# A decoder layer on eight cores: the split of the first expert weights moved behind the bias rows of x1, the norm's last step as a plain tensor_scalar, and a new order of the instructions

## The chip, the cores and the metric

The kernel runs on the 8 cores of one Trainium2 chip. Each core takes 4 of the 32 batches and shares nothing with the others. A core has TensorE (PE in the profile), VectorE (DVE), ScalarE (ACT), GpSimd (POOL) and SyncE (SP), which here issues every transfer. The time is that of the slowest core, in microseconds. Before the change three runs took 148.81, 149.10 and 149.27 us: a median of 149.1 us.

## The reference

For each batch, x has 112 rows of 256 channels and the context 375 rows:

```python
x = layernorm(x + self_attention(x))       # causal, 16 heads of 16, keys and values from a latent of 64
x = layernorm(x + cross_attention(x, ctx)) # 16 heads, 375 keys, scores + bias by distance and head
x = layernorm(x + experts(x))              # router over 8 experts of 256 x 256, the best two, weighted

def layernorm(x):                          # over the 256 channels
    return (x - mean(x)) / sqrt(var(x) + 1e-5)
```

The self-attention's keys and values come from `gelu(x @ Wkd + bkd)`, whose two halves are added and multiplied by `Wku`. The cross-attention's scores are `q k / 4 - slope(head) * distance`. Everything is float32.

## The kernel before

Each engine runs one list of steps, written out by hand as tuples such as `(turned_self, 1, 3)`; the first number is the batch, the others are the strip, quad, chunk or pair. An engine goes through its list strictly in order. Between engines there are semaphores: a step waits for a count and adds to another. The order of the work is thus set by the five lists, and by `BANKS`, a table that gives each matmul result one of the eight PSUM banks. `take` makes TensorE wait until the last holder of that bank has been read. `TAKEN_SELF` and `TAKEN_CROSS` say for each copy of turned probabilities out of PSUM whether ScalarE (`a`) or VectorE (`v`) makes it.

Self-attention of a batch runs as follows. `scores_self` (TensorE, L462) writes the scores of four strips into four banks. `max_self` (VectorE, L912) adds the causal mask and takes the maximum, four instructions a strip. `lower_self` (GpSimd, L1176) subtracts the maximum, `exps_self` (ScalarE, L712) takes the exponential, `turned_self` (TensorE, L474) transposes, `take_self` copies to SBUF (ScalarE L677, VectorE L921), and `weighted_self` (L485) multiplies by the values. `out_self_turned`, `att_self` (VectorE L929 and L932), `att_self_turned` and `out_self` (TensorE, L390) follow. `residual_self` (VectorE, L958) adds x and calls `moments`: L938, L940 and L942. GpSimd raises the variance to the power of minus one half (L1159, `norm_self` there), and `norm_self` on VectorE writes `x1` in `layernorm` (L947):

```python
dve.wait_ge(s[f"rstd{n}"], b + 1)
return nc.vector.scalar_tensor_tensor(out=dst[:], in0=y[:], scalar=mv[n - 1][:, 0:1], ...
```

`x1` then goes two ways: `bias_x1` (GpSimd, L1197) adds the bias row for the residual of the cross-attention, and `x1_turned` (TensorE, L378) transposes it for `queries_cross`, whose results `queries_cross` on VectorE (L891), `queries_hi` on ScalarE and `queries_parts` on GpSimd (L1186) prepare.

The matmuls of cross keys, cross values, cross scores and experts use operands split in two parts, hi and lo, and three products each. The context is split by `ctx_hi` (ScalarE) and `ctx_rest` (GpSimd, L1180). The expert weights come from HBM in four stages; `weights(k)` on ScalarE (L674) copies the hi part and `weights(k)` on GpSimd (L1153) subtracts it for the lo part:

```python
nc.gpsimd.tensor_tensor(weights_parts(1, k), w_stage[k % 2][:], weights_parts(0, k).bitcast(F32), ALU.subtract)
```

Cross-attention goes the same way as self-attention: `scores_cross` (L546), `max_cross` (VectorE, L975), `exps_cross` (L775), `turned_cross` (L557), `take_cross` (ScalarE L677, VectorE L989), `weighted_cross` (L570), and at last `experts_pair` (TensorE L397, VectorE L1066). At the start of the program TensorE runs nine matmuls over ones (`warm_up`, L406) until the first inputs are there, then `latent(0)`, then three more such matmuls (`fill`, L414), and then `queries_self(0)`, which needs the weights `wq`.

Of the kernel before, what the change touches and what calls it, by code (L numbers as in the profile page):

```python
# [14 lines left out]
ALL_BATCH, T, C = 32, 112, 256  # L15
# [32 lines left out]
    ("moe", 1, 1): 1, ("moe", 1, 2): 5, ("moe", 1, 3): 1, ("moe", 2, 0): 5, ("moe", 2, 1): 1, ("moe", 2, 2): 5,
    ("moe", 2, 3): 6, ("moe", 3, 0): 5, ("moe", 3, 1): 1, ("moe", 3, 2): 4, ("moe", 3, 3): 6, ("ot", 0): 0,
    ("ot", 1): 4, ("ot", 2): 1, ("ot", 3): 6, ("otr_s", 0): 5, ("otr_s", 1): 4, ("otr_s", 2): 7, ("otr_s", 3): 5,  # L50
    ("otr_x", 0): 0, ("otr_x", 1): 0, ("otr_x", 2): 2, ("otr_x", 3): 6, ("ps", 0): 2, ("ps", 1): 4, ("ps", 2): 1,
# [1264 lines left out]
```

## Time and profile before

| | |
|---|---|
| median of the timed runs | 149.1 us (148.81 to 149.27) |
| time of the profiled execution | 149.71 us |
| its span, first to last instruction, slowest core (core 5) | 147.9 us |
| spans of the eight cores | 145.4 to 147.9 us |
| TensorE busy | 135.1 us (91%) |
| VectorE busy | 117.3 us (79%) |
| ScalarE busy | 97.6 us (66%) |
| GpSimd busy | 57.8 us (39%) |

The busy times are those of the slowest core. An engine's share is a mean over the whole span: the first few microseconds wait for transfers, the middle has every engine at work, and the last seven have no matmuls at all. A row of the timeline gives the start, the duration, the engine, the line and operation, what is written and read, how many instructions were merged, and in brackets how long the engine had been idle and who ended that. "POOL L1153 TENSOR_TENSOR wexp_lo<-w_stage,wexp_hi" is the GpSimd half of `weights(k)`.

### The profile page before, as it was taken

The page shows a single profiled execution, that of the slowest core. Times are in us where ns is not written, and L with a number is a line of the kernel's source. Part 1 is how long each engine was busy: PE and PEld are TensorE (multiplying, and loading weights), DVE is VectorE, ACT ScalarE, POOL GpSimd, SP SyncE. Part 2 cuts the span into 40 slices and gives each one's busy share as a digit, 9 for nine tenths or more (in the row PEclk, how much of TensorE's full clock was granted, in tenths as well). Part 3 has the DMA queues.
Part 4 walks back from the last instruction along what each step waited for, and adds up shares of the span by engine and source line. Part 5 has one row for each costly group of instructions (what it writes and reads, how often), then busy time and mean ns, then how long its engine had stood idle before and what let it go on. Part 6 is the DMA issues. An engine that isn't in the chain of part 4 may idle for free.

```text
span 147.9 us, 4302 instructions; the slowest of 8 cores (145.4 to 147.9 us)
## 1 busy us (share of the span) xinstructions
PE 135.1 (91%) x1516; PEld 109.0 (74%) x1516; DVE 117.3 (79%) x471; ACT 97.6 (66%) x218; POOL 57.8 (39%) x77
## 2 busy tenths in 40 slices
PE   6699989987899999999999999999999999999910
PEld 2398879965688978788888779777887787777700
DVE  1025889589869999988997997869996987898992
ACT  4013967983599998999999899978785735102000
POOL 8301957689652854196472300011321111120501
PEclk9969999999999999999999999999999999999995
DMA  5899229000340005113000000000000001001011
GB/s 87 135 333 302 79 50 250 19 0 2 105 176 0 7 0 175 75 21 127 0 7 0 4 2 0 4 0 4 2 0 4 0 4 31 0 0 33 0 31 31
DMA packets 4532, 7.78 MB, mean 53 GB/s; under 512 B 576, under 2 KB 3504, under 8 KB 4512
## 3 DMA queue, kind: packets, MB, share of 16 engines
q1 hardware_dynamic: 4512, 7.51, 18.6%
q8 instruction: 12, 0.20, 0.5%
q14 instruction: 8, 0.07, 0.2%
HBM read 7.05 MB, written 0.46 MB: 51 GB/s over the span
## 4 chain that ended last, share of the span: by engine, by line
PE 71%; issue 10%; DVE 7%; DMA 4%; ACT 3%; POOL 2%; SPq 1%; POOLq 0%; DVEq 0%
PE bank L397 18%; PE bank L557 15%; PE bank L390 8%; PE bank L570 8%; PE bank L546 8%; PE bank L474 4%; DMA wq<-in_w_queries_dram 4%; PE bank L462 2%; PE bank L378 2%; PE bank L384 2%; PE bank L485 2%; DVE probs_s L912 2%; ACT L712 1%; PE bank L451 1%; DVE q_x L891 1%
## 5 line engine op out<-in xcount | busy, mean ns | idle before, releaser
L775 ACT ACTIVATE probs_x<-probs_x,nmax_x 112x375 f32<-112x375 f32 x64 | 36.4, 606 | 1.7 <-DVE nmax_x L975 1.5
L975 DVE CUSTOM_DVE_ANT_0 probs_x<-bank,distance_sb 112x375 f32<-112x375 f32 x64 | 32.2, 544 | 3.6 <-PE bank L546 3.2
L557 PE MATMUL bank<-eye_sb,probs_x 112*128 112x112 f32 (+1 forms) x192 | 28.3, 269 | 0.1
L557 PEld LDWEIGHTS bank<-eye_sb,probs_x 112*128 112x128 f32 (+1 forms) x192 | 21.7, 155 | 5.8 <-issue 3.6
L1159 POOL TENSOR_TENSOR rstd<-veps,minus_half 112x1 f32<-112x1 f32 x12 | 6.6, 552 | 43.3 <-DVE veps L942 43.1
L677 ACT ACTIVATE probsT_x<-bank 128x448 f32<-128x448 f32 (+1 forms) x32 | 17.3, 540 | 7.3 <-PE bank L557 7.3
L1176 POOL TENSOR_TENSOR probs_s<-probs_s,nmax_s 112x448 f32<-112x448 f32 x16 | 14.5, 934 | 14.4 <-DVE nmax_s L912 14.4
L397 PE MATMUL bank<-wexp_hi,x2T_lo 128*112 128x512 f32 x32 | 13.6, 425 | 0.0
L912 DVE CUSTOM_DVE_ANT_0 probs_s<-bank,causal_sb 112x112 f32<-112x112 f32 x64 | 12.9, 269 | 0.7 <-PE bank L462 0.7
L397 PE MATMUL bank<-wexp_lo,x2T_hi 128*112 128x512 f32 x32 | 12.6, 394 | 0.0
L397 PE MATMUL bank<-wexp_hi,x2T_hi 128*112 128x512 f32 x32 | 12.6, 392 | 0.0
L570 PE MATMUL bank<-probsT_x,v_x 128*32 128x112 f32 (+1 forms) x384 | 12.3, 263 | 0.0
L1153 POOL TENSOR_TENSOR wexp_lo<-w_stage,wexp_hi 128x1024 fp32r<-128x1024 f32 x4 | 9.6, 2388 | 6.0 <-ACT wexp_hi L674 6.0
L989 DVE COPY probsT_x<-bank 128x448 f32<-128x448 f32 (+1 forms) x16 | 10.0, 623 | 2.1 <-PE bank L557 1.9
L570 PEld LDWEIGHTS bank<-probsT_x,v_x 128*32 128x32 f32 (+1 forms) x384 | 8.7, 110 | 2.8 <-issue 1.6
L1066 DVE SCALAR_TENSOR_TENSOR acc<-bank,coefficients,acc 112x256 f32<-112x256 f32 x20 | 8.8, 479 | 2.4 <-PE bank L397 2.3
L874 DVE SCALAR_TENSOR_TENSOR q_s<-bank,columns_sb 128x224 f32<-128x224 f32 (+1 forms) x6 | 2.9, 524 | 9.8 <-PE bank L390 9.8
L474 PE MATMUL bank<-eye_sb,probs_s 112*112 112x112 f32 x64 | 8.6, 264 | 0.8 <-ACT probs_s L712 0.5
L712 ACT ACTIVATE probs_s<-probs_s 112x448 f32<-112x448 f32 x16 | 9.0, 583 | 0.4 <-POOL probs_s L1176 0.2
L474 PEld LDWEIGHTS bank<-eye_sb,probs_s 112*112 112x112 f32 x64 | 6.4, 133 | 2.8 <-issue 1.9
L1180 POOL TENSOR_TENSOR ctxT_lo<-ctx_sb,ctxT_hi 128x752 fp32r<-128x752 f32 x4 | 7.2, 1792 | 2.2 <-ACT ctxT_hi L677 2.2
L397 PE MATMUL bank<-xwkv_hi,ctxT_lo 128*128 128x256 f32 (+1 forms) x24 | 7.8, 326 | 0.0
(131 smaller groups left out, 323.7 us busy)
## 6 DMA issues: line engine op xcount, KB each, us to landing
w_stage<-in_w_staged_dram SPq DMA_DIRECT2D x4, 512.0 KB, 4.4
ctx_sb<-in_ctx_turned_dram SPq DMA_DIRECT2D x4, 375.0 KB, 4.3
w_outs_sb<-in_w_outs_dram SPq DMA_DIRECT2D x1, 768.0 KB, 10.5
w_stage<-in_w_kv_dram SPq DMA_DIRECT2D x1, 512.0 KB, 7.3
x_in<-in_x_dram SPq DMA_DIRECT2D x4, 112.0 KB, 4.2
out_dram<-y SPq DMA_DIRECT2D x4, 112.0 KB, 1.8
wq<-in_w_queries_dram SPq DMA_DIRECT2D x1, 256.0 KB, 6.1
wku<-in_w_keys_dram SPq DMA_DIRECT2D x2, 128.0 KB, 6.2
```

Source lines behind the costliest of these rows:

```text
L390: mm = pe.matmul(dst, lhsT(g), rhs(g), start=(g == 0), stop=(g == HALF - 1))
L397: mm = pe.matmul(dst, lhsT(l, g), rhs(r, g), start=(g == 0 and l == 1), stop=(g == HALF - 1 and l + r == 0))
L474: mm = pe.transpose(dst[0:T, j * T:(j + 1) * T], probs_s[r][:, j * T:(j + 1) * T], eye_f[0:T, 0:T])
L546: mm = pe.matmul(dst[r][0:T, 0:EVEN_KEYS], q_parts[b % 2][a][row:row + STRIP, head, m, :], k_parts[b % 2][c][row:row + STRIP, m, :], start ...
L557: mm = pe.transpose(dst[0:kn, r * T:(r + 1) * T], probs_x[quad % 3][:, r, k0:k0 + kn], eye_f[0:T, 0:T])
L570: mm = pe.matmul(held["ot", b][row:row + STRIP, j * T:(j + 1) * T], v_x[b % 2][0:kn, c, m * HEADS // 2 + 2 * r + head, :], probsT_x[quad % ...
L677: return nc.scalar.activation(dst, src, ACT.Copy)
L712: nc.scalar.activation(probs_s[r][:], probs_s[r][:], ACT.Exp, scale=-1.0)\
L775: nc.scalar.activation(probs_x[quad % 3][:, r, :], probs_x[quad % 3][:, r, :], ACT.Exp, bias=nmax_x[:, quad % 3, r:r + 1], scale=-1.0).the ...
L912: last = nc.vector.tensor_tensor_reduce(out=probs_s[r][:, j * T:(j + 1) * T], in0=held["ss", b, r][0:T, j * T:(j + 1) * T], in1=causal_sb[ ...
L975: nc.vector.tensor_tensor_reduce(out=probs_x[quad % 3][:, r, :], in0=held["sx", b, j, r][0:T, 0:KEYS], in1=distance_sb[:], scale=-SLOPES[h ...
L1176: nc.gpsimd.tensor_tensor(lowered, lowered, least, ALU.subtract).then_inc(s["lowered_s_sb"], 1)
```

## The change

There are four parts. `layernorm` on VectorE, used twelve times, becomes a `tensor_scalar` with two scalar columns in place of a `scalar_tensor_tensor` that reads `rstd` as a broadcast tensor. The lists of TensorE, ScalarE, VectorE and GpSimd are new; SyncE's list is as it was. `fill` no longer stands in TensorE's list. `BANKS`, `TAKEN_SELF` and `TAKEN_CROSS` are new; VectorE makes 9 of the 16 self copies (7 before) and 16 of the 48 cross copies (16 before). Line numbers after `BANKS` are one or two lower.

```diff
 BANKS = {
-    ("wo_x", 1): 4, ("wo_x", 2): 7, ("wo_x", 3): 6, ("x1T", 0): 1, ("x1T", 1): 6, ("x1T", 2): 7, ("x1T", 3): 3,
+    ("wo_x", 1): 7, ("wo_x", 2): 5, ("wo_x", 3): 4, ("x1T", 0): 4, ("x1T", 1): 0, ("x1T", 2): 4, ("x1T", 3): 0,
...
-TAKEN_SELF = "vvvvaaavvaaavaaa"
-TAKEN_CROSS = "aaavavavvvvavvvaavaaavvaaavvvaaaaaaaavaaaaaaaaaa"
+TAKEN_SELF = "vvvvvvaaavaavava"
+TAKEN_CROSS = "avavavaavavaaavvaavavaavvvvavvaaaaaaavaaaaaaaaaa"
...
             def layernorm(n, dst, y, b):
                 dve.wait_ge(s[f"rstd{n}"], b + 1)
-                return nc.vector.scalar_tensor_tensor(out=dst[:], in0=y[:], scalar=mv[n - 1][:, 0:1],
-                                                      in1=rstd[n - 1][:, 0:1].broadcast_to([T, C]),
-                                                      op0=ALU.subtract, op1=ALU.mult)
+                return nc.vector.tensor_scalar(dst[:], y[:], mv[n - 1][:, 0:1], rstd[n - 1][:, 0:1],
+                                               ALU.subtract, ALU.mult)
...
-                (latent, 0), (fill, 3), (queries_self, 0), (keys_self, 0), (queries_self, 1), (latent, 1),
+                (latent, 0), (queries_self, 0), (keys_self, 0), (queries_self, 1), (latent, 1), (scores_self, 0),
...
-                (lower_self, 1, 3), (norm_self, 0), (weights, 0), (bias_x1, 0), (lower_self, 2, 0),
+                (lower_self, 1, 3), (norm_self, 0), (bias_x1, 0), (ctx_rest, 1), (lower_self, 2, 0),
```

GpSimd, from the first norm to the second, before. L1159 is `norm_self`, L1153 `weights`, L1197 `bias_x1`, L1176 `lower_self`, L1180 `ctx_rest`, L1186 `queries_parts`, L1193 `bias_x`:

```order
L1159 TENSOR_TENSOR rstd<-veps,minus_half 112x1
L1153 TENSOR_TENSOR wexp_lo<-w_stage,wexp_hi 128x2x512
L1197 TENSOR_TENSOR x_in<-x,bias_rows_sb 112x256
L1176 TENSOR_TENSOR probs_s<-probs_s,nmax_s 112x448 x2
L1180 TENSOR_TENSOR ctxT_lo<-ctx_sb,ctxT_hi 128x752
L1186 TENSOR_TENSOR q_x_lo<-q_x,q_x_hi 128x448
```

And now, from the first norm to the bias rows of the second batch (all line numbers one lower):

```order
L1158 TENSOR_TENSOR rstd<-veps,minus_half 112x1
L1196 TENSOR_TENSOR x_in<-x,bias_rows_sb 112x256
L1179 TENSOR_TENSOR ctxT_lo<-ctx_sb,ctxT_hi 128x752
L1175 TENSOR_TENSOR probs_s<-probs_s,nmax_s 112x448 x3
L1185 TENSOR_TENSOR q_x_lo<-q_x,q_x_hi 128x448
L1175 TENSOR_TENSOR probs_s<-probs_s,nmax_s 112x448
L1192 TENSOR_TENSOR x_in<-x_in,bias_rows_sb 112x256
L1152 TENSOR_TENSOR wexp_lo<-w_stage,wexp_hi 128x2x512
L1158 TENSOR_TENSOR rstd<-veps,minus_half 112x1
L1175 TENSOR_TENSOR probs_s<-probs_s,nmax_s 112x448 x4
L1152 TENSOR_TENSOR wexp_lo<-w_stage,wexp_hi 128x2x512
L1196 TENSOR_TENSOR x_in<-x,bias_rows_sb 112x256
```

The first split went from directly behind the first norm to directly ahead of the second. The second split, which stood behind the third norm, now stands between the second norm and that batch's bias rows.

TensorE after the third batch's `scores_self` (L462) before; L485 is `weighted_self(1)`, L451 `values_self(3)`, L378 with `x` is `x1_turned(0)`, L384 `out_self_turned(1)`, L390 `queries_cross(0)`:

```order
L462 MATMUL bank<-k_s,q_s 112x112 [waits attT_s_sb,nmax_s_sb,y1_sb,o_s_sb,ks_sb,qs_sb]
L485 MATMUL bank<-probsT_s,v_s 32x112 [waits vs_sb,taken_s_dve,taken_s_act]
L451 MATMUL bank<-wku,latT 112x256 [waits taken_s_act,lat_sb]
L378 MATMUL bank<-eye_sb,x 128x112 [waits nmax_s_sb,x1_sb,eye_loaded]
L384 MATMUL bank<-eye_sb,o_s 112x128 [waits o_s_sb]
L390 MATMUL bank<-x1T,w_outs_sb 128x112 [waits x1T_sb]
```

And now:

```order
L462 MATMUL bank<-k_s,q_s 112x112 [waits kx_parts,attT_s_sb,taken_s_act,nmax_s_sb,ks_sb,qs_sb]
L378 MATMUL bank<-eye_sb,x 128x112 [waits o_s_sb,x1_sb,eye_loaded]
L485 MATMUL bank<-probsT_s,v_s 32x112 [waits vs_sb,taken_s_act,taken_s_dve]
L390 MATMUL bank<-x1T,w_outs_sb 128x112 [waits nmax_s_sb,x1T_sb]
L451 MATMUL bank<-wku,latT 112x256 [waits o_s_sb,lat_sb]
L384 MATMUL bank<-eye_sb,o_s 112x128 [waits nmax_s_sb,o_s_sb]
```

`x1_turned(0)` moved ahead of `weighted_self(1)`, and its bank is freed by a copy of `o_s`, no longer by a `max_self`.

## Rows read from the trace of the kernel before

**Rows 1.** The page, busy time of each engine on the slowest core.
```profile
PE 135.1 (91%) x1516; PEld 109.0 (74%) x1516; DVE 117.3 (79%) x471; ACT 97.6 (66%) x218; POOL 57.8 (39%) x77
```

**Rows 2.** Stretches of core 5: busy us (instructions) by engine, clock, DMA share, GB/s.
```profile
15.00:20.00 5.00, 4.44 (x29) 3.65 (x28) 3.94 (x22) 4.97 (x12) 5.00 (x6) 1.00 0.20 54
30.00:40.00 10.00, 7.89 (x104) 5.91 (x103) 9.62 (x45) 5.75 (x13) 8.37 (x8) 1.00 0.07 15
45.00:50.00 5.00, 5.00 (x92) 4.69 (x85) 5.00 (x41) 5.00 (x12) 2.91 (x4) 1.00 0.00 2
40.00:130.00 90.00, 89.91 (x1135) 73.27 (x1134) 78.31 (x299) 74.24 (x166) 30.22 (x37) 1.00 0.09 29
```

**Rows 3.** Timeline of core 5, GpSimd and VectorE around the first norm.
```profile
29.86 0.56 POOL L1159 TENSOR_TENSOR rstd<-veps,minus_half 112x1 f32<-112x1 f32 x1 [1.60 <-DVE veps L942]
30.39 2.37 POOL L1153 TENSOR_TENSOR wexp_lo<-w_stage,wexp_hi 128x1024 fp32r<-128x1024 f32 x1
...
30.82 2.21 DVE L947 SCALAR_TENSOR_TENSOR x<-y,mv,rstd 112x256 f32<-112x256 f32 x1
...
44.38 0.48 DVE L947 SCALAR_TENSOR_TENSOR x<-y,mv,rstd 112x256 f32<-112x256 f32 x1
```

**Rows 4.** Timeline of core 5, TensorE: two of its waits between 30 and 40 us.
```profile
33.96 0.38 PE L378 MATMUL bank<-eye_sb,x 112*128 112x112 f32 x2 [1.21 <-DVE nmax_s L912]
...
37.31 1.09 PE L390 MATMUL bank<-w_outs_sb,attT_s 128*112 128x256 f32 x4 [0.40 <-ACT attT_s L685]
```

**Rows 5.** Timeline of core 5, GpSimd and VectorE, 44 to 52 us.
```profile
47.77 3.61 POOL L1176 TENSOR_TENSOR probs_s<-probs_s,nmax_s 112x448 f32<-112x448 f32 x4 [2.09 <-DVE nmax_s L912]
...
44.94 0.55 DVE L975 CUSTOM_DVE_ANT_0 probs_x<-bank,distance_sb 112x375 f32<-112x375 f32 x1
...
46.82 0.28 DVE L912 CUSTOM_DVE_ANT_0 probs_s<-bank,causal_sb 112x112 f32<-112x112 f32 x1
...
49.94 0.25 DVE L929 RECIPROCAL rsum_s<-bank 112x16 f32<-112x16 f32 x1
...
51.13 0.61 DVE L921 COPY probsT_s<-bank 112x448 f32<-112x448 f32 x1
51.66 0.60 DVE L899 SCALAR_TENSOR_TENSOR k_x_lo<-bank,columns_sb,k_x_hi 128x376 fp32r<-128x376 f32 x1
52.18 1.29 DVE L891 TENSOR_SCALAR q_x<-bank,columns_sb 128x112 f32<-128x112 f32 x4
```

**Rows 6.** Start of core 5 with a stretch, then of core 4, then of core 2.
```profile
4.72 0.69 PE L390 MATMUL bank<-xT,columns_sb 128*128 128x112 f32 x4
5.25 0.73 PE L414 MATMUL bank<-x1T 128*128 128x448 bf16 x3
7.76 1.55 PE L390 MATMUL bank<-xT,wq 128*128 128x112 f32 x8 [1.78 <-DMA wq<-in_w_queries_dram]
...
12.25 1.05 PE L462 MATMUL bank<-k_s,q_s 32*112 32x112 f32 x32
...
9.00:10.00 1.00, 1.00 (x7) 1.00 (x7) 0.56 (x2) 0.00 (x0) 0.00 (x0) 0.50 0.89 295
...
6.61 0.59 PE L390 MATMUL bank<-xT,wq 128*128 128x112 f32 x3 [0.93 <-DMA wq<-in_w_queries_dram]
...
7.01 1.15 PE L390 MATMUL bank<-xT,wq 128*128 128x112 f32 x8
...
9.87 1.05 PE L462 MATMUL bank<-k_s,q_s 32*112 32x112 f32 x32
```

**Rows 7.** Spans and mean granted clock by core.
```profile
core 0: 145.8 us, clock 0.993
...
core 5: 147.9 us, clock 0.978
```

**Rows 8.** Timeline of core 5, near the end.
```profile
130.41 0.48 DVE L1059 TENSOR_SCALAR acc<-bank,coefficients 112x256 f32<-112x256 f32 x1
...
133.38 0.20 PEld L378 LDWEIGHTS bank<-eye_sb,x 112*128 112x128 f32 x2 [0.56 <-DVE x L947]
```

More of the change, by code:

```diff
@@ L48 @@
[L48 to L51, printed above, removed]
[31 rows of a table removed]
-    ("vx", 3, 2): 0, ("wo_s", 0): 1, ("wo_s", 1): 4, ("wo_s", 2): 1, ("wo_s", 3): 0, ("wo_x", 0): 3,
@@ L620, in _ @@
-                (turned_self, 1, 0), (values_cross, 0, 2), (turned_self, 1, 1), (out_self, 0), (keys_cross, 0, 1),
-                (turned_self, 1, 2), (turned_self, 1, 3), (scores_self, 2), (weighted_self, 1), (values_self, 3),
-                (x1_turned, 0), (out_self_turned, 1), (queries_cross, 0), (att_self_turned, 1),
-                (turned_self, 2, 0), (out_self, 1), (turned_self, 2, 1), (values_cross, 1, 0), (keys_cross, 1, 0),
-                (scores_cross, 0, 0), (turned_self, 2, 2), (values_cross, 1, 1), (turned_self, 2, 3),
@@ L625, in _ @@
-                (values_cross, 1, 2), (scores_cross, 0, 1), (weighted_self, 2), (scores_self, 3),
-                (turned_cross, 0, 0, 0), (out_self_turned, 2), (keys_cross, 1, 1), (turned_cross, 0, 0, 1),
-                (x1_turned, 1), (turned_cross, 0, 0, 2), (turned_self, 3, 0), (turned_cross, 0, 1, 0),
-                (queries_cross, 1), (att_self_turned, 2), (scores_cross, 0, 2), (turned_cross, 0, 1, 1),
-                (turned_self, 3, 1), (out_self, 2), (turned_cross, 0, 1, 2), (weighted_cross, 0, 0),
@@ new lines, in _ @@
+                (values_cross, 0, 1), (keys_cross, 0, 0), (att_self_turned, 0), (turned_self, 1, 0),
+                (values_cross, 0, 2), (turned_self, 1, 1), (out_self, 0), (turned_self, 1, 2), (keys_cross, 0, 1),
+                (turned_self, 1, 3), (scores_self, 2), (x1_turned, 0), (weighted_self, 1), (queries_cross, 0),
+                (values_self, 3), (out_self_turned, 1), (values_cross, 1, 0), (turned_self, 2, 0),
+                (att_self_turned, 1), (keys_cross, 1, 0), (turned_self, 2, 1), (scores_cross, 0, 0),
@@ new lines, in _ @@
+                (turned_self, 2, 2), (out_self, 1), (turned_self, 2, 3), (scores_self, 3), (keys_cross, 1, 1),
+                (turned_cross, 0, 0, 0), (weighted_self, 2), (turned_cross, 0, 0, 1), (values_cross, 1, 1),
+                (scores_cross, 0, 1), (turned_cross, 0, 0, 2), (turned_self, 3, 0), (values_cross, 1, 2),
+                (weighted_cross, 0, 0), (scores_cross, 0, 2), (turned_self, 3, 1), (out_self_turned, 2),
+                (x1_turned, 1), (turned_self, 3, 2), (turned_cross, 0, 1, 0), (queries_cross, 1),
@@ L816, in _ @@
-                (take_self, 1, 1), (exps_self, 1, 2), (exps_self, 1, 3), (weights, 0), (take_self, 1, 2),
-                (keys_cross, 0, 1), (ctx_hi, 1), (out_self, 1), (values_self, 3), (x1_turned, 0),
-                (exps_self, 2, 0), (att_self_turned, 1), (exps_self, 2, 1), (queries_hi, 0), (take_self, 2, 1),
-                (values_cross, 1, 0), (exps_self, 2, 2), (keys_cross, 1, 0), (exps_self, 2, 3), (take_self, 2, 2),
-                (exps_cross, 0, 0, 0), (values_cross, 1, 1), (take_self, 2, 3), (exps_cross, 0, 0, 1),
@@ L851, in _ @@
[L851 to L855 removed]
+                (keys_cross, 0, 0), (att_self_turned, 0), (values_cross, 0, 2), (exps_self, 1, 2), (weights, 0),
@@ new lines, in _ @@
+                (take_self, 1, 2), (exps_self, 1, 3), (keys_cross, 0, 1), (ctx_hi, 1), (take_self, 1, 3),
+                (x1_turned, 0), (out_self, 1), (exps_self, 2, 0), (values_self, 3), (queries_hi, 0),
+                (exps_self, 2, 1), (take_self, 2, 0), (att_self_turned, 1), (exps_self, 2, 2), (keys_cross, 1, 0),
+                (exps_self, 2, 3), (values_cross, 1, 0), (take_self, 2, 2), (exps_cross, 0, 0, 0),
+                (exps_cross, 0, 0, 1), (take_self, 2, 3), (exps_cross, 0, 0, 2), (exps_cross, 0, 0, 3),
@@ new lines, in _ @@
+                (weights, 1), (take_cross, 0, 0, 0), (keys_cross, 1, 1), (out_self, 2), (exps_self, 3, 0),
+                (exps_self, 3, 1), (values_cross, 1, 1), (exps_self, 3, 2), (take_cross, 0, 0, 2),
+                (exps_self, 3, 3), (exps_cross, 0, 1, 0), (exps_cross, 0, 1, 1), (exps_cross, 0, 1, 2),
+                (values_cross, 1, 2), (exps_cross, 0, 1, 3), (take_self, 3, 1), (x1_turned, 1),
+                (exps_cross, 0, 2, 0), (exps_cross, 0, 2, 1), (ctx_hi, 2), (take_self, 3, 3),
@@ L1094, in _ @@
                 (take_self, 0, 3), (kv_rest,), (max_self, 1, 0), (max_self, 1, 1), (max_self, 1, 2), (att_self, 0),
-                (max_self, 1, 3), (keys_parts, 0, 0), (residual_self, 0), (take_self, 1, 3), (norm_self, 0),
-                (max_self, 2, 0), (max_self, 2, 1), (max_self, 2, 2), (att_self, 1), (max_self, 2, 3),
-                (queries_cross, 0), (keys_parts, 0, 1), (take_self, 2, 0), (residual_self, 1),
+                (max_self, 1, 3), (take_self, 1, 0), (keys_parts, 0, 0), (take_self, 1, 1), (residual_self, 0),
@@ L1098, in _ @@
+                (norm_self, 0), (keys_parts, 0, 1), (max_self, 2, 0), (max_self, 2, 1), (max_self, 2, 2),
+                (queries_cross, 0), (att_self, 1), (max_self, 2, 3), (take_self, 2, 1), (keys_parts, 1, 0),
                 (max_cross, 0, 0, 0), (max_cross, 0, 0, 1), (max_cross, 0, 0, 2), (max_cross, 0, 0, 3),
-                (keys_parts, 1, 0), (norm_self, 1), (max_cross, 0, 1, 0), (max_cross, 0, 1, 1),
-                (max_cross, 0, 1, 2), (max_cross, 0, 1, 3), (max_self, 3, 0), (max_self, 3, 1), (max_self, 3, 2),
@@ L1101, in _ @@
-                (max_self, 3, 3), (att_self, 2), (take_cross, 0, 1, 0), (take_self, 3, 0), (keys_parts, 1, 1),
-                (queries_cross, 1), (max_cross, 0, 2, 0), (max_cross, 0, 2, 1), (max_cross, 0, 2, 2),
-                (max_cross, 0, 2, 3), (take_cross, 0, 1, 2), (residual_self, 2), (max_cross, 0, 3, 0),
-                (max_cross, 0, 3, 1), (max_cross, 0, 3, 2), (max_cross, 0, 3, 3), (norm_self, 2),
-                (keys_parts, 2, 0), (take_cross, 0, 2, 1), (max_cross, 1, 0, 0), (take_cross, 0, 2, 2),
@@ L1126, in _ @@
-                (norm_cross, 2), (residual_experts, 0), (x2_rest, 2), (norm_experts, 0), (experts_pair, 1, 0),
+                (residual_self, 1), (max_self, 3, 0), (max_self, 3, 1), (max_self, 3, 2), (max_self, 3, 3),
+                (take_cross, 0, 0, 1), (keys_parts, 1, 1), (max_cross, 0, 1, 0), (max_cross, 0, 1, 1),
+                (max_cross, 0, 1, 2), (max_cross, 0, 1, 3), (take_self, 3, 0), (norm_self, 1),
+                (max_cross, 0, 2, 0), (max_cross, 0, 2, 1), (att_self, 2), (take_self, 3, 2),
@@ new lines, in _ @@
+                (take_cross, 0, 1, 0), (max_cross, 0, 2, 2), (queries_cross, 1), (max_cross, 0, 2, 3),
+                (take_cross, 0, 1, 2), (max_cross, 0, 3, 0), (max_cross, 0, 3, 1), (max_cross, 0, 3, 2),
+                (max_cross, 0, 3, 3), (residual_self, 2), (max_cross, 1, 0, 0), (max_cross, 1, 0, 1),
+                (max_cross, 1, 0, 2), (max_cross, 1, 0, 3), (take_cross, 0, 2, 2), (keys_parts, 2, 0),
+                (att_self, 3), (norm_self, 2), (take_cross, 0, 3, 1), (keys_parts, 2, 1), (max_cross, 1, 1, 0),
```

208 lines of the change are left out of this document (103 added, 105 removed), and 62 rows, old and new, of the table BANKS.

## The prediction, made before the result was known

> **What bounds the kernel now.** I read the busy shares first [rows 1]: TensorE 91%, VectorE 79%, ScalarE 66%. TensorE is the candidate, and the question is where its missing 9% lie. The table by stretch [rows 2] answers it. TensorE is idle for 5.00 - 4.44 = 0.56 us between 15 and 20, for 10.00 - 7.89 = 2.11 between 30 and 40, and for 0.09 in the 90 us from 40 to 130. The rest is the start and the last 7 us without matmuls. So whatever TensorE waits in the first 40 us is added to the end one for one. Core 5 shows this against core 2: its self scores start 12.25 - 9.87 = 2.38 us later [rows 6], and its span of 147.9 is 2.1 above core 0's 145.8 [rows 7].
>
> The reader should then ask why TensorE stops at 32.75. The row says that it waited 1.21 us for a `max_self` of VectorE [rows 4]. VectorE had no idle time there, but one of its instructions is odd: `norm_self(0)` took 2.21 us, while the same instruction takes 0.48 at 44.38 [rows 3]. It began 0.43 us after GpSimd's `weights(0)` (30.39 to 32.76) and ended at 33.03, just behind it. It was held for 2.21 - 0.48 = 1.73 us. Behind it in VectorE's list stood `max_self(2,0)`, and that frees the bank of `x1_turned(0)`; everything after, `queries_cross`, `keys_parts`, `att_self(1)`, came 1.73 us late too, which gives among others the wait of 0.40 for `attT_s` [rows 4]. All 8 cores show the long instruction at this place.
>
> The Trainium skill has the rule (SBUF — State Buffer, "Who interferes with whom"): a VectorE instruction with two inputs in SBUF contends with a GpSimd instruction that reads SBUF, and whoever starts first blocks the other for its whole length. The row agrees: it ended 0.27 us behind the split. The same section counts a plain `tensor_scalar` among the operations that can contend when both operands are in SBUF. By that rule the new form alone removes no stall, and the order has to.
>
> **The split moves.** `weights(0)` leaves the gap between `rstd` and `bias_x1(0)`. GpSimd's next item is then `bias_x1(0)`, which waits for the norm's result, so nothing of GpSimd can run beside `norm_self(0)`. VectorE gets back 1.73 us, and `norm_self(0)` also stands directly behind `residual_self(0)`. It should start at about 30.45, as `rstd` ends at 29.86 + 0.56 = 30.42 [rows 3], and end by 30.9 in place of 33.03. `x1_turned(0)` now comes straight behind `scores_self(2)` and its bank waits for nothing on VectorE. So the 2.11 us of TensorE's idle time between 30 and 40 go: -2.11.
>
> The new place of the split, ahead of the second norm, lies beside `max_cross(0,0)` and `residual_self(1)`. These read one operand from PSUM. Rows 5 show GpSimd's `lower_self` from 47.77 to 51.38 beside `max_self` instructions that keep their 0.28. I cost this at nothing. The expert weights are first needed beyond 100 us, and the transfers keep their list, so later splits delay nothing.
>
> `weights(1)` is moved between `norm_self(1)` and `bias_x1(1)`, where it could hit VectorE's `norm_self(1)`. Count both lists from the end of `max_self(3,0)`. GpSimd: four `lower_self` 3.61 and a split 2.37 [rows 3, 5], 5.98 us. VectorE: 12 `max_self` parts at (49.94 - 46.82)/16 = 0.195, 2.34; a copy 0.53, `keys_parts` 0.52, four `max_cross` 46.82 - 44.94 = 1.88, a copy 0.53 [rows 5]: 5.80 us. The norm would meet the last 0.2 us of the split. Bounds: 0 when VectorE is held up elsewhere, and 1.9 (2.37 - 0.5) when GpSimd is late by a whole split. I take 0.2 on VectorE and nothing on TensorE, as `x1_turned(1)` stands several steps behind its neighbours.
>
> **The new lists.** ScalarE now does `weights(0)`, some 1.05 us, ahead of `exps_self(1,3)` and `take_self(1,2)`. By my count `exps_self(1,3)` ends near 30.0, and TensorE, done with `keys_cross(0,1)` at 29.7, waits for it: +0.3. VectorE takes two self copies more, 2 x 0.53 = 1.1 us, against 1.73 returned. Between 45 and 50 us VectorE and ScalarE are both busy for all of 5.00 us [rows 2], so this stretch decides whether the gain is kept. The tightest spot is `scores_cross(0,2)`: it needs banks that `max_cross(0,1)` frees. Counting on with the durations above, TensorE arrives at 47.6 and VectorE frees the last at 48.05: a wait of 0.45. The count is no better than a few tenths, so it lies between 0 and 0.45, and I take the middle: +0.2. Bounds for all new waits of the lists together, against the 0.5 taken: 0, and 2.5 if VectorE arrives two microseconds later than counted.
>
> **The fill goes.** The three matmuls take 0.73 us, but core 5 waits for `wq` until 7.76 anyway [rows 6]: nothing by themselves. They cover idle time, though. Core 5 was idle for 1.78 us, and its clock fell to 0.50, the 1.2 GHz level [rows 6]; core 4 was idle for 0.93 and kept 2.4 GHz. Without the fill core 5 is idle from 5.41 to 7.76, 2.35 us, and core 4 about 1.5. The price of a fall is read from the step from the first query matmul to the self scores: 12.25 - 7.76 = 4.49 us on core 5, 9.87 - 7.01 = 2.86 on core 2, so 1.63. The slowest core has paid it already, and a core of 145.8 that falls comes to 147.4, below 147.9. For the slowest core of the profiled execution I take 0. Bounds: 0 and +1.6.
>
> **The norm's form.** Twelve instructions of 0.48. The nearest row is a `tensor_scalar` of the same size out of PSUM, 0.48 [rows 8], so I take no saving. It cannot be below nothing or above 0.48 - 0.15, the size of a one-column `tensor_scalar`. Two of them lie on the path: the wait of 0.56 of the weight load for `x` at 133.38 [rows 8] and the last norm. That is 0 to -0.6. The Trainium skill (VectorE: DVE Perf Modes, "Mode 2×_2P — use both read ports for one tensor") says that a float32 `tensor_scalar` from SBUF to SBUF yields two elements a cycle; by that each would lose some 0.13 us, an estimate from its clock, and the two on the path some 0.3 together.
>
> **Sum.** -2.11 (the stall) + 0.3 + 0.2 (the new lists) + 0 (the fill) + 0 (the form) = -1.6 us. The profiled execution took 149.71 with a span of 147.9, so 1.81 us lie around the span, and it was 0.6 slower than the median of 149.1. From 149.71 the sum gives 148.1; from the median, 147.5. I forecast 147.5 us.
>
> **Rivals.**
> - *The fill's cover was needed.* Cores that kept their clock now fall as well. For: every core waits for `wq`, and 1.78 idle was enough. Against: the slowest core had fallen. The median run's slowest span was some 147.3; with a core that is late by 0.6 and falls too it spans 147.9 to 148.9, which is 149.7 to 150.7 with what lies around it, less 1.6: 148.1 to 149.1. Chance 0.18, of which 0.13 below 148.65.
> - *The stall goes and others take its place.* VectorE's two copies more and ScalarE's earlier `weights(1)` eat the 1.6 us between 40 and 60, where neither has idle time: about 149.1. Chance 0.12.
> - *VectorE's list starves TensorE.* `residual_self(1)` now stands ahead of `max_self(3)` and `max_cross(0,1)`. It needs `out_self(1)`; if that is late, the whole list is, and TensorE stands at `scores_cross(0,2)`. It decides from 1.6 us of lateness beyond what is counted; with 2.1 to 3 us, 149.6 to 150.5. For: 45 to 50 us is full. Against: by my count VectorE is some 3 us of work ahead of before there. Chance 0.12.
> - *More than the stall.* The banks let TensorE lose the 0.56 between 15 and 20 us too, and the short norm counts: 147.5 - 0.5 - 0.5 = 146.5. Chance 0.08.
>
> The forecast has 0.50. What a measurement here can tell from no change is about 0.3%, 0.45 us. Faster: 0.50 + 0.13 + 0.08 = 0.71; the same 0.05 + 0.12 = 0.17; slower 0.12. The range from 146.4 to 149.2 leaves out the third rival and little else.
>
> **What would show it.** `norm_self(0)` near 0.5 us or less on all cores; TensorE idle below 0.6 us between 28 and 40; `norm_self(1)` below 0.7. The fill's part is in the clock between 5 and 12 us: if more than two cores show 0.50 there, the first rival has a hand in it. If TensorE has an idle microsecond ahead of `scores_cross(0,2)`, or ScalarE's exponentials are waited for after 42 us, the second or third is right. The prediction is wrong if `norm_self(0)` is short and the span has not shrunk by a microsecond.

## The result, and the profile after

The changed kernel takes 146.7 us (146.50 and 146.88) where the kernel before took 149.1 us beside it. The ratio is 0.984, with a 95% interval of 0.981 to 0.988. That is 2.4 us less, where 1.6 were forecast, and inside the range. Executions in which the cores of a die ran at a lower granted clock throughout, two here, are left out of every time below.

| profiled execution | before | after |
|---|---|---|
| its time | 149.71 us | 146.50 us |
| span of the slowest core | 147.9 (core 5) | 144.7 (core 1) |
| spans of the eight cores | 145.4 to 147.9 | 141.9 to 144.7 |
| TensorE busy | 91% | 93% |
| VectorE busy | 79% | 80% |

The first look is at the busy shares of the page, which answer [rows 1]:

```profile
PE 134.8 (93%) x1513; PEld 110.0 (76%) x1513; DVE 115.9 (80%) x473; ACT 96.5 (67%) x216; POOL 57.8 (40%) x77
```

TensorE's busy time is nearly the same, 134.8 against 135.1. The time went from what lies between.

**The stall is gone.** The instructions of the norm's line (min, median and max in ns, first and last start), on core 1, to be set against the 2.21 us of [rows 3]:

```profile
L946 DVE TENSOR_SCALAR x<-y,mv,rstd x8: 404/413/502, 29.6 to 129.8; 112x256 f32<-112x256 f32 x8
```

None took longer than 0.50 us, here and on the other seven cores. GpSimd and VectorE around the second norm, core 1:

```profile
38.47 2.38 POOL L1152 TENSOR_TENSOR wexp_lo<-w_stage,wexp_hi 128x1024 fp32r<-128x1024 f32 x1
...
42.84 3.61 POOL L1175 TENSOR_TENSOR probs_s<-probs_s,nmax_s 112x448 f32<-112x448 f32 x4 [0.31 <-DVE nmax_s L911]
46.41 2.41 POOL L1152 TENSOR_TENSOR wexp_lo<-w_stage,wexp_hi 128x1024 fp32r<-128x1024 f32 x1
...
48.47 0.50 DVE L946 TENSOR_SCALAR x<-y,mv,rstd 112x256 f32<-112x256 f32 x1
```

`weights(1)` ended at 46.41 + 2.41 = 48.82 and `norm_self(1)` met its tail, from 48.47. It took 0.50 where its like take 0.41: it lost 0.1 us. It did not wait for the end of the split and then run its whole length.

**One core, before and after.** The slowest cores mix the change with the clock, so I compare core 2, whose steps are short from the first queries on in both profiles. Its span went from 145.8 to 142.2, by 3.6 us. Busy time in three stretches (TensorE, its weight loads, VectorE, ScalarE, GpSimd, then clock, DMA share, GB/s), the kernel before:

```profile
10.00:28.00 18.00, 17.35 (x198) 15.40 (x198) 13.76 (x79) 14.46 (x31) 11.49 (x13) 1.00 0.61 160
28.00:40.00 12.00, 9.87 (x123) 7.53 (x123) 10.05 (x47) 7.37 (x16) 10.25 (x10) 1.00 0.29 74
40.00:139.00 99.00, 98.72 (x1162) 79.34 (x1160) 88.26 (x333) 73.41 (x168) 31.24 (x41) 1.00 0.08 22
```

The kernel after:

```profile
10.00:28.00 18.00, 17.39 (x182) 15.14 (x178) 14.80 (x81) 14.28 (x30) 11.67 (x13) 0.95 0.58 160
28.00:40.00 12.00, 11.94 (x168) 10.12 (x164) 10.45 (x61) 10.06 (x22) 10.74 (x10) 1.00 0.30 89
40.00:136.00 96.00, 95.44 (x1116) 77.09 (x1114) 85.45 (x321) 69.42 (x160) 30.42 (x40) 1.00 0.07 21
```

Between 28 and 40 us the idle time went from 2.13 to 0.06. By landmarks, one step at a time: `scores_self(0)` starts 0.66 us earlier (9.87 to 9.21). `scores_self(2)` is only 0.15 earlier (27.93 to 27.78), so 0.51 were lost in between. `values_cross(2,1)` is 2.95 earlier (70.14 to 67.19), so 2.80 were won. The last expert matmul ends 3.44 earlier, 0.49 more, and the tail after it gives 0.15. The sum is -0.66 + 0.51 - 2.80 - 0.49 - 0.15 = -3.6.

The 0.51 are not all the lists' doing. Core 2's granted clock was 0.81 from 15 to 19 us, and from `scores_self(1)` to the start of `out_self(0)` it lost 0.25 us, though these steps stand in the same order in both lists; it took 7.23 for them, where core 7, with a clock of 1.00, took 6.97 and core 2 before 6.98. From `out_self(0)` to `scores_self(2)` it lost 0.34, and that is the new order; ahead of `scores_self(1)` it had won 0.08. `scores_self(1)` before, then after:

```profile
18.20 1.05 PE L462 MATMUL bank<-k_s,q_s 32*112 32x112 f32 x32
...
17.46 1.23 PE L462 MATMUL bank<-k_s,q_s 32*112 32x112 f32 x32
```

**All eight cores.** In both TensorE lists the same steps stand ahead of `scores_self(0)`, `(1)` and `(2)`, but for the fill, so the distances between their starts can be compared on every core (us, lowest to highest core):

| | before | after |
|---|---|---|
| start of `scores_self(0)` | 9.64 to 12.25 | 9.21 to 11.43 |
| from there to `scores_self(1)` | 8.17 to 8.49 | 8.17 to 8.46 |
| from there to `scores_self(2)` | 9.72 to 9.79 | 10.06 to 11.08 |
| from there to the end of the span | 117.7 to 118.0 | 114.3 to 114.5 |

Behind `scores_self(2)` every core won about 3.5 us. Between `scores_self(1)` and `(2)` every core lost, from 0.3 to 1.3 us.

**Why 2.80 and not 2.11.** The idle time in brackets is counted from the modelled end of the step in front, but a step that isn't followed by a stall overlaps with the next one. TensorE of core 2 before, around its stalls:

```profile
29.82 0.69 PE L451 MATMUL bank<-wku,latT 128*112 128x256 f32 x2
31.73 0.38 PE L378 MATMUL bank<-eye_sb,x 112*128 112x112 f32 x2 [1.23 <-DVE nmax_s L912]
...
34.13 0.55 PE L474 MATMUL bank<-eye_sb,probs_s 112*112 112x112 f32 x4
35.08 1.09 PE L390 MATMUL bank<-w_outs_sb,attT_s 128*112 128x256 f32 x4 [0.40 <-ACT attT_s L685]
36.42 0.56 PE L474 MATMUL bank<-eye_sb,probs_s 112*112 112x112 f32 x4 [0.25 <-DVE k_x_lo L899]
```

The same steps on core 2 after:

```profile
30.99 0.60 PE L451 MATMUL bank<-wku,latT 128*112 128x256 f32 x2
31.42 0.60 PE L384 MATMUL bank<-eye_sb,o_s 128*112 128x128 f32 x4
...
36.14 1.03 PE L390 MATMUL bank<-w_outs_sb,attT_s 128*112 128x256 f32 x4
37.00 0.55 PE L474 MATMUL bank<-eye_sb,probs_s 112*112 112x112 f32 x4
37.48 0.76 PE L462 MATMUL bank<-k_s,q_s 32*112 32x112 f32 x20
```

From `values_self(3)` (L451) to the next step are 31.42 - 30.99 = 0.43 us with no stall. Before they were 31.73 - 29.82 = 1.91. The stall shown as 1.23 thus cost 1.91 - 0.43 = 1.48. `out_self` (L390): 0.86 from start to start now, 1.34 before, so the 0.25 shown cost 0.48. The 0.40 shown cost 0.95 - 0.48 = 0.47. With the wait of 0.15 in the same stretch, worth 0.28 in this way, the four of them shown as 2.03 cost 2.71. That is the 2.80 within 0.1. It is worked out from the two traces and had no experiment to itself.

**The fill's cover is missed.** The first steps of the slowest core 1 and of core 2, after. First core 1:

```profile
6.36 2.02 PE L390 MATMUL bank<-xT,wq 128*128 128x112 f32 x8 [0.60 <-ACT latT L692]
8.17 1.06 PE L442 MATMUL bank<-latT,wku 128*128 128x112 f32 x4
...
11.03 1.05 PE L462 MATMUL bank<-k_s,q_s 32*112 32x112 f32 x32
```

Then core 2:

```profile
6.35 1.12 PE L390 MATMUL bank<-xT,wq 128*128 128x112 f32 x8 [0.60 <-ACT latT L692]
7.31 0.61 PE L442 MATMUL bank<-latT,wku 128*128 128x112 f32 x4
...
9.21 1.05 PE L462 MATMUL bank<-k_s,q_s 32*112 32x112 f32 x32
```

The same eight query matmuls take 2.02 and 1.12 us, and the next four 1.06 and 0.61. I read core 1 as being at the 1.2 GHz level from these durations, because the clock column reads 1.00 on both cores there. Cores 0, 1, 5 and 6 start their self scores at 11.03 to 11.43 us, with long steps until after 10 us, and have spans of 144.2 to 144.7. Cores 2, 3, 4 and 7 start them at 9.21 to 9.32 and have spans of 141.9 to 142.8. In the kernel before it was one core, core 5 at 12.25; the seven others were at 9.64 to 10.36. So four cores of eight pay some 1.8 us (11.03 - 9.21) at the start, and the slowest core sets the time.

### The profile page after: what moved, and what is told of

It reads as the page before. It is cut to its first block, busy times and chain, and to the rows that moved or that the text cites. A ratio compares the mean times of both kernels' runs of the same rounds, so it can differ in the third digit from the quotient of the medians.

```text
span 144.7 us, 4298 instructions; the slowest of 8 cores (141.9 to 144.7 us)
## 1 busy us (share of the span) xinstructions
PE 134.8 (93%) x1513; PEld 110.0 (76%) x1513; DVE 115.9 (80%) x473; ACT 96.5 (67%) x216; POOL 57.8 (40%) x77
## 4 chain that ended last, share of the span: by engine, by line
PE 72%; issue 9%; POOL 6%; DVE 4%; DMA 4%; ACT 2%; SPq 1%; POOLq 0%; DVEq 0%; ACTq 0%
PE bank L397 16%; PE bank L557 15%; PE bank L390 10%; PE bank L570 8%; PE bank L546 8%; DMA x_in<-in_x_dram 4%; POOL probs_s L1175 3%; PE bank L474 3%; PE bank L406 2%; PE bank L462 2%; PE bank L378 2%; PE bank L485 2%; PE bank L384 2%; POOL ctxT_lo L1179 1%; DVE acc L1064 1%
## 5 line engine op out<-in xcount | busy, mean ns | idle before, releaser
L774 ACT ACTIVATE probs_x<-probs_x,nmax_x 112x375 f32<-112x375 f32 x64 | 35.9, 604 | 1.1 <-DVE nmax_x L973 1.1
```

Source lines behind the costliest of these rows:

```text
L774: nc.scalar.activation(probs_x[quad % 3][:, r, :], probs_x[quad % 3][:, r, :], ACT.Exp, bias=nmax_x[:, quad % 3, r:r + 1], scale=-1.0).the ...
```

## The experiments

Twelve runs in three groups. Within a group the kernel before ran on the same chip, with a median of 148.4, 148.5 and 148.1 us, so kernels of different groups are compared by their ratios.

### Only the split, in the old order

```diff
-                (lower_self, 1, 3), (norm_self, 0), (weights, 0), (bias_x1, 0), (lower_self, 2, 0),
+                (lower_self, 1, 3), (norm_self, 0), (bias_x1, 0), (weights, 0), (lower_self, 2, 0),
```

> The kernel before with one change: GpSimd does bias_x1(0) ahead of weights(0). My theory: the 2.2 us of norm_self(0) become 0.48, VectorE is 1.7 us earlier, TensorE's waits of 1.2 and 0.4 between 30 and 40 us go, and the time falls by 1.2 to 1.8 us. Rival: the stall only moves, since the split now lies beside later work and ctx_rest(1) and lower_self(2,0) come as late as before; then the time falls by less than 0.5 us.

147.71 us, ratio 0.996 (0.993 to 0.999). The stall is gone: on core 4 every norm is short.

```profile
L947 DVE SCALAR_TENSOR_TENSOR x<-y,mv,rstd x8: 475/482/486, 28.3 to 130.4; 112x256 f32<-112x256 f32 x8
```

But the time is only 0.6 us shorter (0.2 to 1.0). Timeline of core 4, the slowest, GpSimd, ScalarE, then TensorE:

```profile
28.82 0.74 POOL L1197 TENSOR_TENSOR x_in<-x,bias_rows_sb 112x256 f32<-112x256 f32 x1 [0.96 <-DVE x L947]
29.52 2.36 POOL L1153 TENSOR_TENSOR wexp_lo<-w_stage,wexp_hi 128x1024 fp32r<-128x1024 f32 x1
31.83 1.83 POOL L1176 TENSOR_TENSOR probs_s<-probs_s,nmax_s 112x448 f32<-112x448 f32 x2
...
32.81 0.58 ACT L712 ACTIVATE probs_s<-probs_s 112x448 f32<-112x448 f32 x1 [1.95 <-POOL probs_s L1176]
...
33.44 0.59 PE L474 MATMUL bank<-eye_sb,probs_s 112*112 112x112 f32 x4 [1.12 <-ACT probs_s L712]
```

The split now stands in front of `lower_self(2,0)`. ScalarE's exponential waits 1.95 us for that, and TensorE waits 1.12 for the exponential, in the place of the 1.2 that went. The later waits of 0.40 and 0.25 are gone, though, and from `scores_self(2)` to the end six of the eight cores took 116.7 to 116.9 us against 117.7 to 118.0 before, 1.1 less. Cores 4 and 5, the slowest, took 117.9 and 117.4; on core 4 TensorE stood idle for another 0.86 us ahead of `scores_self(3)`. My theory, that this one swap takes 1.2 us or more off the time, fell. The rival's mechanism is seen, the wait changes its owner, but the 0.6 us lie between the 0.5 that it allowed and the theory.

### Only the norm's form, in the old order

```diff
-                return nc.vector.scalar_tensor_tensor(out=dst[:], in0=y[:], scalar=mv[n - 1][:, 0:1],
-                                                      in1=rstd[n - 1][:, 0:1].broadcast_to([T, C]),
-                                                      op0=ALU.subtract, op1=ALU.mult)
+                return nc.vector.tensor_scalar(dst[:], y[:], mv[n - 1][:, 0:1], rstd[n - 1][:, 0:1],
+                                               ALU.subtract, ALU.mult)
```

> The kernel before with the norm as tensor_scalar, the order kept. My theory: norm_self(0) is held behind the split as before, some 2.1 us; the other eleven take 0.41 in place of 0.48; the time falls by 0.1 to 0.3 us. Rival: the plain form does not contend, norm_self(0) takes 0.4 and the time falls by 1.5 us or more.

147.86 us, ratio 0.996 (0.994 to 0.999), 0.6 us less. The form alone doesn't free the norm:

```profile
L947 DVE TENSOR_SCALAR x<-y,mv,rstd x8: 402/413/2084, 28.5 to 130.4; 112x256 f32<-112x256 f32 x8
```

Seven of eight took 0.41 and not 0.48; the eighth was held behind the split for 2.08 us. So a `tensor_scalar` from SBUF to SBUF is held by GpSimd as well, as the Trainium skill (SBUF — State Buffer, "Who interferes with whom") says. The row of `norm_self(1)` above agrees less well with that section's full blocking: it began 0.35 us ahead of the split's end and lost only 0.1. Each instruction saves 0.07 us, and two on the path would be 0.14. From `scores_self(2)` to the end all eight cores took 117.5 us, where they took 117.7 to 118.0 before: some 0.35 us less. Of that, 0.13 lie at the held norm, since TensorE's idle time ahead of `x1_turned(0)` is 1.08 us on core 4 and was 1.21. What makes up the rest of the 0.6 is open; its interval is 0.2 to 0.9 us. The hold is as the theory had it; the time is above the theory's 0.1 to 0.3, which its interval reaches, and far from the rival's 1.5 or more.

### Only the fill taken out, in the old order

```diff
-                (latent, 0), (fill, 3), (queries_self, 0), (keys_self, 0), (queries_self, 1), (latent, 1),
+                (latent, 0), (queries_self, 0), (keys_self, 0), (queries_self, 1), (latent, 1),
```

> The kernel before without the three fill matmuls. Theory of the clock: some cores stay at or fall to 0.50 until 10 to 12 us, self scores start near 11.2 in place of 9.9, and the slowest core is 0 to 1.5 us later. Rival: the fill only delayed queries_self(0) by up to 0.7 us where its matmuls ran at the low clock, so the time falls by 0.3 to 0.7 us.

148.96 us, ratio 1.007 (1.003 to 1.011): 1.0 us slower. Span and mean clock by core:

```profile
core 1: 147.2 us, clock 0.988
...
core 3: 148.2 us, clock 0.985
...
core 5: 147.7 us, clock 0.987
```

Cores 1, 3 and 5 had the long steps until after 10 us, as in the kernel after, and began their self scores at 11.24 to 11.30; the other five began them at 9.18 to 9.62 and had spans of 145.1 to 145.7. On core 3 it begins so:

```profile
6.47 2.05 PE L390 MATMUL bank<-xT,wq 128*128 128x112 f32 x8 [0.72 <-DMA wq<-in_w_queries_dram]
```

### The changed kernel with the fill again

```diff
-                (latent, 0), (queries_self, 0), (keys_self, 0), (queries_self, 1), (latent, 1), (scores_self, 0),
+                (latent, 0), (fill, 3), (queries_self, 0), (keys_self, 0), (queries_self, 1), (latent, 1), (scores_self, 0),
```

> The changed kernel with the three fill matmuls put back between latent(0) and queries_self(0). Theory: the cores whose clock was low until 10.4 us (four of eight, spans 144.2 to 144.7 against 141.9 to 142.8) now rise by 7.4 us at the latest; the slowest core is near 143 and the time 0.8 to 1.5 us lower than the changed kernel's 146.7, so 145.2 to 145.9. Rival: the low clock comes back through the late wq in one core of eight in nearly each run, and the slowest core does not change: 146.5 to 147.

145.7 us, ratio 0.982 (0.978 to 0.986), where the changed kernel had 0.984 beside another run of the kernel before: by the times the two are not told apart here. No core had long steps at the start. One core fell later, core 0, with a span of 144.8. Two stretches of it:

```profile
15.00:18.00 3.00, 1.24 (x10) 0.99 (x11) 1.47 (x3) 2.99 (x7) 1.66 (x1) 1.00 0.29 66
19.00:21.00 2.00, 2.00 (x38) 1.64 (x40) 1.76 (x3) 0.41 (x1) 0.39 (x1) 0.50 0.61 192
```

TensorE was busy for 1.24 of the 3 us from 15 to 18, and then the granted clock was 0.50.

### Five fills, the form back, the split back

The changed kernel unchanged, in the same group as three variants:

> The changed kernel once more, beside the others on one chip. Both theories: a ratio to before of 0.981 to 0.987. In the trace some cores have the low clock until 10 us and are 1.5 to 2 us behind the others.

145.92 us, ratio 0.982 (0.977 to 0.987). Three cores (0, 1, 5) with long steps until after 10 us, 144.1 to 144.5.

Five fill matmuls in place of none:

```diff
-                (latent, 0), (queries_self, 0), (keys_self, 0), (queries_self, 1), (latent, 1), (scores_self, 0),
+                (latent, 0), (fill, 5), (queries_self, 0), (keys_self, 0), (queries_self, 1), (latent, 1), (scores_self, 0),
```

> The changed kernel with five fill matmuls between latent(0) and queries_self(0). Theory of the clock: five cover the wait for wq on every core, no core rises later than 7.5 us or falls between 5 and 12, and the time is 0.8 to 1.5 us below the changed kernel's. Rival: where they run at the low clock (0.37 us each) they end behind wq's arrival and delay queries_self(0) by 0.5 to 0.9 us, so that most or all of the gain is lost.

145.67 us, ratio 0.981 (0.975 to 0.986): 0.25 below, which this group can't tell from nothing, and less than the 0.8 to 1.5 of the theory. The spans say more: one core with 144.2, which fell after 17 us, the others 142.0 to 142.8.

The norm with its old form:

```diff
-                return nc.vector.tensor_scalar(dst[:], y[:], mv[n - 1][:, 0:1], rstd[n - 1][:, 0:1],
-                                               ALU.subtract, ALU.mult)
+                return nc.vector.scalar_tensor_tensor(out=dst[:], in0=y[:], scalar=mv[n - 1][:, 0:1],
+                                                      in1=rstd[n - 1][:, 0:1].broadcast_to([T, C]),
+                                                      op0=ALU.subtract, op1=ALU.mult)
```

> The changed kernel with the norm as scalar_tensor_tensor again. Theory: 0.48 in place of 0.41 in twelve instructions, two or three of them on the path: 0.1 to 0.3 us slower than the changed kernel. Rival, that the form is part of the main gain: 0.6 us slower or more.

146.28 and 146.49 us, ratio 0.985 (0.978 to 0.991): 0.5 above the changed kernel, inside the uncertainty. It fits two instructions on the path at 0.07 each as well as nothing. Beside the split `norm_self(1)` took 0.62 to 0.63 us in this form, and 0.48 to 0.50 in the other.

The split of `weights(0)` back in its old place, with all else of the new order:

```diff
-                (lower_self, 1, 3), (norm_self, 0), (bias_x1, 0), (ctx_rest, 1), (lower_self, 2, 0),
+                (lower_self, 1, 3), (norm_self, 0), (weights, 0), (bias_x1, 0), (ctx_rest, 1), (lower_self, 2, 0),
                 (lower_self, 2, 1), (lower_self, 2, 2), (queries_parts, 0), (lower_self, 2, 3), (bias_x, 3),
-                (weights, 0), (norm_self, 1), (lower_self, 3, 0), (lower_self, 3, 1), (lower_self, 3, 2),
+                (norm_self, 1), (lower_self, 3, 0), (lower_self, 3, 1), (lower_self, 3, 2),
```

> The changed kernel with weights(0) on GpSimd back between the first rstd and bias_x1(0). Theory: norm_self(0) is held some 2 us, x1_turned(0) comes 1.7 us late and TensorE waits 1.2 to 1.8 us more around 31 us; 1.0 to 1.8 us slower than the changed kernel. Rival, that the new order carries the gain by itself because x1_turned(0) has work to hide behind: less than 0.5 us slower.

147.54 us, ratio 0.993 (0.989 to 0.997): 1.6 us slower than the changed kernel, by the medians and by the ratios. The norm is held again, and TensorE stops ahead of `x1_turned(0)`. Core 4, the norm's line, then the timeline:

```profile
L946 DVE TENSOR_SCALAR x<-y,mv,rstd x8: 405/413/2429, 27.2 to 128.5; 112x256 f32<-112x256 f32 x8
...
27.14 2.35 POOL L1152 TENSOR_TENSOR wexp_lo<-w_stage,wexp_hi 128x1024 fp32r<-128x1024 f32 x1
...
29.74 0.38 PE L378 MATMUL bank<-eye_sb,x 112*128 112x112 f32 x2 [1.06 <-issue]
```

So in the new order the place of the split is worth 1.6 us, and in the old one 0.6. "issue" says that the view names no releaser here. The norm ended at about 27.2 + 2.43 = 29.6, just ahead of 29.74, so it is the one that was waited for, as the theory had it. The idle time shown at this step is 0.50 to 1.43 us by core; core 4's is in the middle.

### The fill again, and the wait at `turned_self(1,3)`

The last group had more executions of each, to tell smaller differences. The changed kernel:

> The changed kernel, as the measure for the other three on this chip. Both theories: a ratio to before of 0.980 to 0.987.

146.44 us, ratio 0.988 (0.982 to 0.993). On core 1 `wq` came late, and on core 2 `xT` (0.80 us of idle time ahead of the second queries), and here the trace has the fall itself: both cores read 0.50 from 9 to 12 us. Two rows of core 1, TensorE's step and a stretch:

```profile
7.93 1.24 PE L390 MATMUL bank<-xT,wq 128*128 128x112 f32 x8 [2.27 <-DMA wq<-in_w_queries_dram]
...
9.00:12.00 3.00, 3.00 (x16) 3.00 (x16) 1.04 (x3) 0.60 (x2) 0.00 (x0) 0.50 0.97 293
```

After 2.27 us of idle time the granted clock was 0.50, the 1.2 GHz level, to 12 us. Its span is 145.0. Cores 5 and 6 had the long steps from the first queries on, with 143.9 and 144.5.

With three fills:

> The changed kernel with three fill matmuls. Theory of the clock: 0.4 to 1.0 us below the changed kernel, since no core keeps the low clock until 10 us. Rival, that some other core falls for another reason in each execution and sets the time: within 0.3 us of it.

145.35 us, ratio 0.981 (0.977 to 0.985).

With five:

> The changed kernel with five fill matmuls. Theory: as with three or 0.1 us better, 0.4 to 1.0 us below the changed kernel. Rival: the longer fill delays the cores that rise late, and it is slower than with three by 0.3 us or more.

145.35 us (144.92 to 145.91), ratio 0.982 (0.978 to 0.986). In the profiled execution all eight cores lie together, between these two:

```profile
core 1: 143.1 us, clock 0.985
...
core 6: 142.2 us, clock 0.988
```

None had long steps at the start. Three and five fills are the best versions run, and not told apart: 1.1 us below the changed kernel by the medians, and with five 0.6%, or 0.9 us, by the ratios. In the group before it was 0.25. In both groups that had the changed kernel beside it, every version with a fill lies below, but the intervals of the ratios overlap. The slowest core alone leaves it unsettled; all the cores say more. In these two groups 20 of the 64 cores of the changed kernel had a span of 143.9 us or more, and 10 of the 184 with a fill. So a fill is very likely faster, by somewhere from 0.2 to 1.1 us. What is plain in each trace is the start: no core with long steps in any version of the changed kernel with a fill.

The last run goes at the new wait of `turned_self(1,3)`. On top of five fills, ScalarE makes `exps_self(1,3)` ahead of `weights(0)`:

```diff
-                (keys_cross, 0, 0), (att_self_turned, 0), (values_cross, 0, 2), (exps_self, 1, 2), (weights, 0),
-                (take_self, 1, 2), (exps_self, 1, 3), (keys_cross, 0, 1), (ctx_hi, 1), (take_self, 1, 3),
+                (keys_cross, 0, 0), (att_self_turned, 0), (values_cross, 0, 2), (exps_self, 1, 2), (exps_self, 1, 3),
+                (weights, 0), (take_self, 1, 2), (keys_cross, 0, 1), (ctx_hi, 1), (take_self, 1, 3),
```

> The changed kernel with five fill matmuls, and on ScalarE exps_self(1,3) ahead of weights(0) and take_self(1,2). Theory, that TensorE's wait at turned_self(1,3) is this order's: scores_self(2) starts 0.3 to 0.5 us earlier against scores_self(1), and the time falls by 0.2 to 0.4 us against five fills alone. Rival: take_self(1,2) and ctx_hi(1) come half a microsecond later and the wait moves to weighted_self(1); no change.

145.58 us, ratio 0.982 (0.978 to 0.986): no change. From `scores_self(1)` to `scores_self(2)` the fastest cores take 9.97 us instead of 10.07. The wait only went on to the next step, on core 7:

```profile
29.26 0.97 PE L485 MATMUL bank<-probsT_s,v_s 112*32 112x112 f32 x32 [0.16 <-ACT probsT_s L676]
```

`weighted_self(1)` needs the copies that ScalarE now makes later. The rival was right: ScalarE has this microsecond of work to do ahead of the same step in either order.

## Why the prediction was right or wrong

**The stall: right in mechanism, too small in size.** `norm_self(0)` is short on the traces of after, and putting the split back brings the hold (2.43 us) and 1.6 us. The term -2.11 was the sum of the idle times as the view shows them. By the distances from start to start the stalls of that stretch cost 2.7, because a step that isn't stalled overlaps the next. The direction agrees with the split put back, where core 4 shows 1.06 us of idle time and the time is 1.6 us longer, but that idle time differs from core to core (0.50 to 1.43), so it is no test of the size.

**"The split moves" was told as if the split did it.** One swap in the old order gives 0.6 us on the slowest core and 1.1 on most. It needs the rest of the new order, where `lower_self(2,0)` to `(2,3)` come before the split. The sum came out since the whole order was in the change, but the step of the argument that gives -2.11 to the move of the split alone is wrong. What is late next was asked for VectorE and TensorE, and not for ScalarE behind GpSimd.

**The new lists: the +0.3 was there, the +0.2 was not, and a wait nobody counted was.** Where nothing else was late, `scores_self(1)` to `(2)` took 10.06 us (core 7) against 9.72 to 9.79 before: 0.3, as counted for `exps_self(1,3)`. Cores 0 and 2 took 10.29 and 10.32, with a clock of 0.81 on the way. The other five took 10.27 to 11.08, and there something else is late. GpSimd on core 1, then TensorE's `turned_self(1,2)` and `turned_self(1,3)`:

```profile
25.71 0.73 POOL L1192 TENSOR_TENSOR x_in<-x_in,bias_rows_sb 112x256 f32<-112x256 f32 x1 [1.11 <-DMA x_in<-in_x_dram]
...
28.00 0.59 PE L474 MATMUL bank<-eye_sb,probs_s 112*112 112x112 f32 x4 [0.40 <-ACT probs_s L711]
...
29.84 0.60 PE L474 MATMUL bank<-eye_sb,probs_s 112*112 112x112 f32 x4 [0.22 <-ACT probs_s L711]
```

GpSimd's `bias_x(2)` waits for a transfer of x, and `lower_self(1,2)`, `exps_self(1,2)` and `turned_self(1,2)` come late behind it. GpSimd's order is the same before. But TensorE then had `keys_cross(0,1)` ahead of `turned_self(1,2)`, and that covered it: waits of up to 0.77 us for x left the stretch at 9.7 to 9.9 in the four profiles of the old order, and three cores with waits of 0.85 to 1.58 took 10.3 to 10.7. In the new list `turned_self(1,2)` comes first. On cores 1, 3, 4, 5 and 6 GpSimd waited 1.11, 0.95, 0.31, 0.70 and 0.90 us, and they took 11.08, 10.96, 10.27, 10.66 and 10.79. Only core 4's 10.27 is near the 0.3 that was counted. With a fill it is no different: one core of the run with three fills waited 1.44 us for x and took 11.39. The prediction looked for what the new order makes late, and not for what the old order had covered. This is read from the profiles: no run puts `turned_self(1,2)` back, so what that would give is not shown.

The second wait did not come. `scores_cross(0,2)` follows its predecessor with no idle time:

```profile
47.22 0.79 PE L570 MATMUL bank<-probsT_x,v_x 128*32 128x112 f32 x24
47.94 0.43 PE L546 MATMUL bank<-k_x_hi,q_x_lo 32*112 32x376 f32 x4
```

**`norm_self(1)`: right.** 0.2 was counted on VectorE and nothing on TensorE; it was 0.1 and nothing.

**The fill at 0: the term that failed.** It was reasoned from one core that had already fallen. In the six profiles of kernels without the fill, four, four, three, three, two and one core had long steps from the first queries until after 10 us; in the five with a fill in the new order, none. The cover is worth 1.0 us in the old order, and in the new one probably 0.2 to 1.1. The bounds of 0 to +1.6 held it. On the side of the gain, the fill itself delayed the cores whose `wq` was in time: core 2 before starts its queries at 7.01, after at 6.35, and that 0.66 was counted as nothing too. The first rival had a hand in it, as the test in the prediction said it would show (more than two slow cores), though by the durations, since the clock column reads 1.00 on them. Its time of 148.1 to 149.1 did not come, since the rest gained more.

**The form at 0: nearly.** 0.41 us against 0.48, so 0.07 each and 0.14 for the two on the path, within the bounds. The estimate of 0.13 each that the prediction works out from the Trainium skill (VectorE: DVE Perf Modes, "Mode 2×_2P — use both read ports for one tensor") was too large; the measured rows decide. Its effect on the time, 0.6 in the old order and 0.5 in the new, is not told apart from 0.14; by the distances of the eight cores it is some 0.35 in the old order, with the held norm in it.

**The sum.** For core 2: -0.66 (start) + 0.51 (0.34 the new lists, 0.25 the clock, less 0.08) - 2.80 (stalls) - 0.64 (later steps and tail) = -3.6. A core with the long start gives back 1.8 of that. The slowest cores of the two profiles differ so, from landmark to landmark: the start 12.25 and 11.03, -1.22; to `scores_self(1)` 8.17 and 8.26, +0.09; to `scores_self(2)` 9.75 and 11.08, +1.33; from there 117.73 and 114.33, -3.40. That is -3.2, and the slowest core after has both the long start and the late x. The forecast of -1.6 thus has errors of opposite sign that partly cancelled: the stall was taken too small, the later steps and tail at nothing, and so were the fill's cover and the late x. That it came within 0.8 us is in part luck. The 146.5 of the fourth rival is near the measured time, but not for its reasons: the idle time between 10 and 28 us did not go (0.65 before, 0.61 after). What the 0.49 us between 67 and 135 us are made of was not traced to a step.
